# Moving the sum with x and the third statistics on VectorE, and splitting the second norm between two copies on ScalarE

### What does this kernel compute?

```python
h = transformer_conv(layer_norm(x, ln1_g, ln1_b), ...)   # beta * skip + (1 - beta) * out
x = x + h                                                # x_l
h2 = layer_norm(x, ln2_g, ln2_b)                         # z2, the second norm
h2 = relu(h2 @ W1.T + b1) @ W2.T + b2                    # 128 -> 512 -> 128
return x + h2
# then, outside: x = x + the above; h = relu(_layernorm(x)), the third norm
```

### What does the change do?

Two edits in the attention node stage. On VectorE the addition that makes `x_xl` no longer stands right behind the second norm's variance; it stands behind the second norm's offset. So the third statistics of the ending group now come right behind the variance. On ScalarE all eight tiles of `h_of` stand ahead of the first copy of z, and the first half of `z2_of` stands between the two copies of z; the second half stays behind the second copy. No instruction is added or taken away.

```diff
                         if load:
-                            h_of(*load, range(4))
+                            h_of(*load, range(G))
                         if prep:
                             copy_z(prep[0], 0)
-                        if load:
-                            h_of(*load, range(4, G))
+                        if gating:
+                            z2_of(gating[0], gating[1], gating[3], 0)
                         if prep:
                             copy_z(prep[0], 1)
                         if gating:
-                            z2_of(gating[0], gating[1], gating[3], 0)
                             z2_of(gating[0], gating[1], gating[3], 1)
...
                             v.tensor_scalar(var2[:], mv2[:, :, 1], EPS, None, ALU.add).then_inc(S["var2"], 1)
-                            v.tensor_tensor(x_xl[:, ring], x_l[:, slot], x_sb[:, ring], ALU.add).then_inc(S["xxl_ready"], 1)
                         if ending:
                             g, slot, use, ring, lap = ending
                             dve.wait_ge(S["y_ready"], 2 * g + 2)
...
                         if gating:
-                            g, slot, use, *_ = gating
+                            g, slot, use, ring, lap = gating
                             dve.wait_ge(S["rstd2"], g + 1)
                             v.scalar_tensor_tensor(norm2[:, slot, 1], mv2[:, :, 0], -1.0, norm2[:, slot, 0], ALU.mult, ALU.mult).then_inc(S["norm2_ready"], 1)
+                            v.tensor_tensor(x_xl[:, ring], x_l[:, slot], x_sb[:, ring], ALU.add).then_inc(S["xxl_ready"], 1)
```

### What does the profiler show before the change?

The page is one execution under the profiler, slowest core; times in us unless marked ns, Lnnn a source line. Parts: engine busy times, 40 slices in busy tenths (PEclk is TensorE's granted clock), DMA queues, the critical chain, the costliest instruction groups (busy, mean ns, idle before and its releaser), DMA issues. The chain is left out here.

```text
span 3546.1 us, 56764 instructions
## 1 busy us (share of the span) xinstructions
PE 2276.2 (64%) x13730; PEld 1826.3 (52%) x13730; DVE 2282.9 (64%) x9173; ACT 1725.3 (49%) x4075; POOL 2351.8 (66%) x2429
## 2 busy tenths in 40 slices
PE   0002887877877774799999999996444343455554
PEld 0002777777766672566666666664333332444444
DVE  8886666666666664678878878884111111677777
ACT  8994233332333332588888888885111111343433
POOL 5554777777777771665565556562777775777776
PEclk9999999999999995899999999998555555555555
DMA  6553233333333332233333434441666664556676
GB/s 204 177 177 94 83 101 91 91 101 91 91 101 92 91 101 63 70 109 102 111 106 102 106 104 108 101 104 67 130 131 128 132 130 103 130 142 146 145 153 124
DMA packets 253889, 401.94 MB, mean 113 GB/s; under 512 B 56515, under 2 KB 165456, under 8 KB 253728
## 3 DMA queue, kind: packets, MB, share of 16 engines
q1 hardware_dynamic: 183670, 265.77, 25.5%
q0 software_dynamic: 63424, 133.57, 19.7%
q10 hardware_dynamic: 6682, 1.46, 0.3%
HBM read 241.74 MB, written 160.29 MB: 113 GB/s over the span
## 5 line engine op out<-in xcount | busy, mean ns | idle before, releaser
L1159 POOL DMA_INDIRECT agg<-rows,at_n x392 | 393.8, 1005 | 149.6 <-issue 116.3
L1657 POOL DMA_INDIRECT aggc<-rows,at_nc x392 | 406.1, 1036 | 113.2 <-issue 104.8
L628 POOL DMA_INDIRECT zs<-z_table,at_s x392 | 381.3, 973 | 112.9 <-issue 102.5
L628 POOL DMA_INDIRECT zd<-z_table,at_d x392 | 374.0, 954 | 119.4 <-issue 110.9
L1482 POOL DMA_INDIRECT h2s<-h_table,at_s x392 | 373.3, 952 | 113.2 <-issue 90.2
L1535 PE MATMUL p_sum<-h2s,same 128*128 128x129 f32 x784 | 206.3, 439 | 310.8 <-DMA h2s<-h_table,at_s 206.6
L1233 PE MATMUL p_f<-w_t,act 128*128 128x128 f32 x3136 | 383.8, 278 | 0.0
L1222 PE MATMUL p_f<-z_t,w_t 128*128 128x512 f32 x784 | 374.9, 612 | 4.3 <-ACT act L1294 4.1
L1233 PEld LDWEIGHTS p_f<-w_t,act 128*128 128x128 f32 x3136 | 361.2, 192 | 22.2 <-issue 22.2
L1535 PEld LDWEIGHTS p_sum<-h2s,same 128*128 128x128 f32 x784 | 174.6, 323 | 342.4 <-issue 275.3
L1522 DVE TENSOR_SCALAR same<-dst_sb,dst_g 128x128 f32<-128x128 uint16 x392 | 83.9, 302 | 404.1 <-DMA dst_sb<-dst 370.5
(11 more groups left out here) (317 smaller groups left out, 6444.7 us busy)
## 6 DMA issues: line engine op xcount, KB each, us to landing
rows<-rows_sb SPq DMA_DIRECT2D x49, 576.0 KB
h_table<-h2b SPq DMA_DIRECT2D x49, 516.0 KB, 2.9
rows<-rows_sb SPq DMA_DIRECT2D x49, 516.0 KB
xa<-in_x_dram SPq DMA_DIRECT2D x49, 512.0 KB, 3.7
z_table<-za SPq DMA_DIRECT2D x49, 512.0 KB, 2.9
dst_sb<-dst SPq DMA_DIRECT2D x98, 256.0 KB
xb<-in_x_dram SPq DMA_DIRECT2D x49, 512.0 KB, 4.0
x_table<-x1b SPq DMA_DIRECT2D x49, 512.0 KB
```

The lines of the kernel that those rows point to most:

```text
L628: pool.indirect_dma_start(out=to[:, slot, k], out_offset=None, in_=z_table, in_offset=bass.IndirectOffsetOnAxis(ap=at[:, slot, k:k + 1], a ...
L1159: pool.indirect_dma_start(out=agg[:, ring, k], out_offset=None, in_=rows0, in_offset=bass.IndirectOffsetOnAxis(ap=at_n[:, ring, k:k + 1], ...
L1657: pool.indirect_dma_start(out=agg[:, slot, k], out_offset=None, in_=rows1, in_offset=bass.IndirectOffsetOnAxis(ap=at_n[:, slot, k:k + 1], ...
```

### How long did it take before?

| what | value |
|---|---|
| median of 3 runs | 3551.7 us |
| the profiled execution's own time | 3547.84 us |
| its span, first to last instruction | 3546.1 us |
| mean granted TensorE clock, whole span | 0.837 |
| PE busy over the span | 2276.2 us (64%) |
| DVE busy | 2282.9 us (64%) |
| ACT busy | 1725.3 us (49%) |
| POOL busy | 2351.8 us (66%) |

### Faster or slower?

New time over old: 0.9867, so faster.

| | before | changed |
|---|---|---|
| median | 3549.27 us (4 runs, 3542.35 to 3558.76) | 3501.86 us (4 runs, 3499.29 to 3507.27) |
| ratio of changed to before | | 0.9867, 95% interval 0.984 to 0.9893 |
| span of the profiled execution | 3546.1 us | 3499.7 us |
| node stage: first copy of the table to last store of h2 issued | 1055.7 us | 1007.7 us |
| step in the loop without a branch | 20.50 us | 19.17 us |

The change makes the kernel 1.3% faster; the forecast was 3502 us, range 3489 to 3524. The gain is in the stage that the change touches: it is 48.0 us shorter, the span 46.4 us. Outside the stage nothing was changed, yet what the profiled executions of the nine kernels of this document take there varies from 2483.9 to 2492.0 us.

What follows compares the result with a forecast made beforehand. TensorE sets the step and waits for ScalarE's late second norm. 47 x 1.30 = 61.1 less 12.3 at branches, plus 0.9 in filling, is 49.7 us off 3547.8: 3498, with 3.9 for the median 3502 us; range 3489 to 3524.

Steps and rivals of the forecast that it cites:

- The step without the two waits: Node stage: TensorE's waits before both transposes of z2 go, 0.78 and 0.52 us, 1.30 together; step 20.50 to 19.20 us.
- ScalarE's margins: Idle time left to ScalarE: 0.27 us ahead of z's first copy, 0.21 ahead of z2's copy, 0.02 at the second transpose.
- The power: GpSimd's second-norm power falls from 2.50 to 1.64 us beside statistics; offset starts at T + 2.01, T being the variance's start.
- VectorE's part costs, and brings nothing: The earlier offset is worth nothing to TensorE in a regular step; everything behind the aggregates on VectorE is 0.21 us later.
- the filling of the pipeline: TensorE's long wait of 17.8 us ends by the second norm, so the shorter power gains 0.9 us there.
- VectorE's round: VectorE's own list takes 18.63 us a step, which fits 19.20 with 0.57 to spare.
- The branch: At 8 back branches VectorE's 3.01 us stall makes TensorE wait 2.00 us in `up`, taking back 12.3 us.
- The sum: Whole kernel: 61.1 us from 47 steps, less 12.3 at branches, plus 0.9 in the filling: 49.7 us gained.
- A late ScalarE: Rival: ScalarE stays late for TensorE's second transpose, so only 0.78 us a step goes; 28 us gained, 3523 us; chance 0.07.
- a power of 2.50 us behind the offset: Rival: GpSimd's power stays at 2.50 us and VectorE's 19.49 us becomes the bound; 25 us gained, 3527 us; chance 0.07.
- the slower rival: Rival: the second norm's offset comes late, delaying ScalarE's second copy of z and TensorE's transposes; 3600 us; chance 0.04.
- the rival of no change: Rival: VectorE is late after stalls, TensorE waits in `up` beyond 8 steps, 0.8 us a step; 3540 us; chance 0.05.

Runs made afterwards that it cites:

- the first experiment: VectorE's edit alone, that is, the changed kernel with ScalarE's order of before; 3547.71 us, ratio to before 1.0004.
- second: ScalarE's edit alone, that is, the changed kernel with VectorE's order of before; 3496.45 us, ratio to before 0.9862.
- third: The changed kernel with VectorE's 54 steps of the node stage written out, without a loop; 3474.96 us, ratio to before 0.9802.
- last: ScalarE's edit with VectorE's order of before and VectorE's 54 steps written out; 3470.66 us, ratio to before 0.9803.

### Why was the prediction right?

- **The step without the two waits.** Forecast 19.20 us, measured 19.17. Counting from starts (1.30) and not from printed idle times (0.97) was right: the printed ones would have given 19.53. ScalarE's margins were forecast at 0.27 ahead of the first copy, 0.21 ahead of the copy of z2, 0.02 at the second transpose; measured 0.28, 0.19, and transposes 1.34 apart where PE's own work takes 0.44 + 0.90, so 0.00. Only where the loop is entered and at its 8 branches is ScalarE late, by 0.1 (last section). The skips now start 0.44 behind the first transposes where it was 0.47, which is the 0.03 between 19.20 and 19.17.
- **The power.** Forecast 1.64 and an offset at T + 2.01; measured 1.68 and T + 2.05, the aggregates at T + 3.27 for T + 3.22. The cause given, the sum with x beside it, holds: in ScalarE's part alone, where the sum stands beside the power, its median is 2.50 again; in VectorE's part alone it is 1.68.
- **VectorE's part costs, and brings nothing.** That the earlier offset is worth nothing in a regular step was forecast; the first experiment shows it. It costs 0.2 at each of 8 branches, 1.6 us of the stage. The 0.9 us counted for it in the filling of the pipeline is not told apart: from the stage's start to the second step, the kernels with VectorE's part are shorter than those without it by 0.2 (first experiment), 1.2 (second) and 0.3 (third against last), each from one execution.
- **VectorE's round.** Forecast 0.57 us to spare in a step. With its loop written out VectorE waits 23.9 us in 34 steps for PE, 0.70 a step, and with the power done twice its round of 20.06 is 1.6 more than 19.17 - 0.70. So 18.63 was 0.16 too long.
- **The branch.** Forecast a wait of 2.00 us in `up` at each of 8, 16 us together; they are 1.83 to 2.07, together 15.4. Less the 3.7 of before, they take back 11.7 us, where 12.3 was forecast. What the forecast lacks is that PE comes out of two of them at a lower clock, 1.5 us each.
- **The sum.** 49.7 us forecast; the stage gives 48.0. By the starts of `turn_z2`, 46 steps give 1.33 each, 61.2 us, less 14.7 at the branches (11.7 in waits, 2 x 1.5 by the clock); the last step gives 0.65, the filling and the first step together 1.1. That is 48.2.
- **Luck.** That the forecast of 3502 us meets the measured 3501.9 to 0.1 us is luck. The forecast gain was 49.7 us and the measured one, between medians, 47.4, so 2.3 too much; and it was taken from the median of three runs, 3551.7, where that of four is 3549.3, 2.4 lower. The two differences cancel, and both are smaller than what other phases vary by.
- **A reading that was too smooth.** The clock does not fall to half only behind the stage. In the earlier trace rows the slice just ahead of it, the 16th, has 5 as well. Nothing in the forecast hangs on it.
- **The rivals.** A late ScalarE came true only where h's tiles were put back; a power of 2.50 us behind the offset was not tried as such, but doubling the power makes VectorE the bound, as that rival's condition had it. A longer wait of ScalarE for the offset (the slower rival) never came in the changed kernel: POOL was still idle 2.89 us before the power in the step shown, where 2.7 was forecast. Waits of PE in `up` at more than the 8 branches (the rival of no change) did not come either: there are two others in the stage, 0.26 and 0.19 us.

### What carries over to other kernels?

- In a list that is worked off in order, put what the busiest engine waits for into the first gap that it fits, and move work that nobody waits for yet ahead of the gap. Reckon with starts; both halves of such an edit can be needed: here one alone was worth 27.9 us of 48.0, the other alone nothing.
- A shorter instruction on an engine that is not late is worth nothing (here the power, 0.82 us a step). Before it is paid for with an instruction moved behind a wait, reckon the round of the engine that carries both, that is, what its own list takes from one step to the next.
- Once the main waits are gone, look at the engine's loop branch: here it was worth another 18.6 us, by writing out the loop of one engine alone.

### What did the runs show of the hardware?

TensorE's clock can fall behind a short wait inside a busy stage; in the changed kernel it fell when TensorE was already at work again. Of the changed kernel's eight waits at branches, those of 2.00 us (before 1706.17) and 2.07 (before 2258.99) were followed by twelve up matmuls of 7.30 us, the six of 1.83 to 1.98 by twelve of 5.79 or 5.80. The first of them and an undisturbed one, by stretch (start:end and length, then busy time and count of PE, PEld, DVE, ACT and POOL, and behind them the granted clock, DMA share, GB/s):

```profile
1706.17:1713.40 7.23, 7.23 (x13) 2.51 (x13) 6.88 (x22) 5.08 (x9) 2.28 (x3) 0.76 0.29 42
1786.39:1792.10 5.71, 5.71 (x12) 1.86 (x12) 5.47 (x15) 5.06 (x9) 2.54 (x3) 1.00 0.29 54
```

The 0.76 of the first stretch is a mean of the two levels, 2.4 and 1.2 GHz. The same wait and what comes behind it, in finer stretches:

```profile
1704.17:1706.17 2.00, 0.00 (x1) 0.01 (x1) 1.90 (x12) 0.92 (x3) 1.52 (x2) 1.00 0.85 277
1706.17:1707.10 0.93, 0.93 (x2) 0.48 (x3) 0.79 (x5) 0.90 (x2) 0.63 (x2) 1.00 0.60 79
1707.20:1710.50 3.30, 3.30 (x6) 1.13 (x4) 3.23 (x7) 1.76 (x3) 1.56 (x2) 0.50 0.46 70
1710.60:1713.40 2.80, 2.80 (x8) 0.73 (x6) 2.66 (x12) 2.42 (x4) 0.00 (x0) 1.00 0.00 0
```

During the wait and for the first 0.93 us of work the clock is at its upper level, then at the lower one with PE busy throughout, then at the upper one again. The wait's length alone does not decide: in ScalarE's part alone a wait of 1.86 was followed by 7.30, and one of 1.92 by 5.79. In the loop of before, of VectorE's part alone and of the two kernels with h's tiles moved back or moved alone, where no such wait is longer than 1.33 us, the clock never falls, nor does it in the two kernels with VectorE's loop written out. With the power done twice, all eight waits at the branches (3.8 to 4.1 us) were followed by longer matmuls, as here:

```profile
1966.73 8.44 PE L1224 MATMUL p_f<-z_t,w_t 128*128 128x512 f32 x12 [3.99 <-ACT act L1296]
```

What decides between the two kinds at about 2 us stays open.

VectorE stalls 2.86 to 3.21 us at its taken back branch, 8 times in every kernel with the loop, and not at all when the steps are written out. PE shows no stall there. ScalarE shows a small one: where the loop is entered and at each of the 8 branches its copy of z2 starts 0.73 us behind PE's first transposes (1858.56 to 1859.29 above), in all other steps but the first 0.64 (1839.39 to 1840.03). The second transposes come 1.43 behind the first there, in place of 1.33, so that ScalarE's place in the loop costs about 0.1 us nine times. It is the same in the two kernels with VectorE's loop written out, so it does not come from VectorE; what it is was not tried.
